# Local attention on one core: the residual's halves split around the biases, the projection moved between the two turns of probabilities

### What does this kernel compute?

```python
h = shift_token(x)                      # half of the channels come from the token before
q, k, v = split(h @ wqkv)               # 8 heads of 64
q = l2norm(q) * qs;  k = l2norm(k) * ks
q, k = rotary_xpos(q, k)
sim = (8 * q) @ k.T                     # window of 64 and the one before, masked
o = softmax(sim) @ v
x = x + o @ wo                          # projection and residual
```

### What was edited?

On the PE the output projection of a tile stands between the turns of the two halves of probabilities (which belong to different tiles, at lags 4 and 3). On ScalarE the copy of the weighted values, which the projection reads, stands before the squares. On VectorE the first half of the residual stands between maxima and biases, the second behind the biases. `add_x` does one half per call.

```diff
 PE, step:
-            for r in range(2):
-                if there(P_LAG[r]):
-                    turn_probs(*back(n, t, P_LAG[r]), r, there)
+            if there(P_LAG[0]):
+                turn_probs(*back(n, t, P_LAG[0]), 0, there)
             if there(OUT_LAG):
                 out_project(*back(n, t, OUT_LAG), there)
+            if there(P_LAG[1]):
+                turn_probs(*back(n, t, P_LAG[1]), 1, there)
 ACT, step:
+            if there(PV_LAG + 1):
+                keep_oT(*back(n, t, PV_LAG + 1))
             if there(QK_LAG):
                 squares(*back(n, t, QK_LAG))
-            if there(PV_LAG + 1):
-                keep_oT(*back(n, t, PV_LAG + 1))
 DVE:
-        def add_x(n, b, t):
+        def add_x(n, b, t, r):
             dve.wait_ge(wo_done.sem, wo_done.tile(n, t, 1))
             dve.wait_ge(h_ready.sem, h_ready.tile(n, min(t + 1, TT - 1), 1))
-            for r in range(2):
-                x = xs[64 * r:64 * r + 64, b, r + t * P:r + (t + 1) * P]
-                dve.tensor_tensor(x, ps[64 * r:64 * r + 64, BANK["out"], 0:P], x, ALU.add).then_inc(x_added.sem, 1)
+            x = xs[64 * r:64 * r + 64, b, r + t * P:r + (t + 1) * P]
+            dve.tensor_tensor(x, ps[64 * r:64 * r + 64, BANK["out"], 0:P], x, ALU.add).then_inc(x_added.sem, 1)
 DVE, step:
+            on, ot = back(n, t, OUT_LAG)
             if there(MAX_LAG):
                 maxima(*back(n, t, MAX_LAG))
+            if there(OUT_LAG):
+                add_x(on, b + (t - OUT_LAG) // TT, ot, 0)
+            if there(MAX_LAG):
                 biases(*back(n, t, MAX_LAG))
             if there(OUT_LAG):
-                on, ot = back(n, t, OUT_LAG)
-                add_x(on, b + (t - OUT_LAG) // TT, ot)
+                add_x(on, b + (t - OUT_LAG) // TT, ot, 1)
```

### What does the profiler show before the change?

How to read it: one execution, slowest core, us unless ns; L and a number is a source line. 1 busy time by engine, 2 the same in 40 slices (tenths; PEclk the granted TensorE clock), 3 DMA queues, 4 the chain that set the end, 5 groups by cost and what they waited for, 6 DMA issues and landing times.

```text
span 1155.5 us, 28201 instructions
## 1 busy us (share of the span) xinstructions
PE 1037.2 (90%) x8896; PEld 624.2 (54%) x8896; DVE 901.2 (78%) x1416; ACT 787.0 (68%) x2012; POOL 591.2 (51%) x541
## 2 busy tenths in 40 slices
PE   4899999999998969999999979986999999997995
PEld 2445455454553336666666665433666666666442
DVE  2658778778785687999999965656999999995785
ACT  3555665666665458999999974226999999996344
POOL 4001101011010377999999952118899999993222
PEclk9999999999999999999999999998999999998998
DMA  6000000000000011111111101010111111110001
GB/s 176 1 10 2 10 10 0 9 9 0 9 1 1 1 47 23 35 29 36 27 36 27 35 20 40 1 28 19 31 38 27 36 27 36 27 30 17 0 28 47
DMA packets 62066, 28.63 MB, mean 25 GB/s; under 512 B 41098, under 2 KB 52148, under 8 KB 62004
## 3 DMA queue, kind: packets, MB, share of 16 engines
q1 hardware_dynamic: 62004, 27.86, 11.3%
HBM read 8.82 MB, written 2.10 MB: 9 GB/s over the span
## 4 chain that ended last, share of the span: by engine, by line
PE 50%; issue 17%; DVE 16%; POOL 7%; ACT 4%; DMA 3%; SPq 1%; DVEq 1%; POOLq 1%; ACTq 0%
PE ps_b L1199 6%; PE ps_b L1347 6%; PE ps_a L412 5%; PE ps_a L391 4%; PE ps_a L415 4%; PE ps_a L402 4%; PE ps_b L1356 4%; PE ps_b L1269 3%; DVE b_ss L1534 3%; PE ps_b L1253 3%; PE ps_b L1294 3%; POOL b_qk L1134 3%; DVE a_nmax L712 3%; PE ps_a L378 2%; DVE b_rc L1527 2%
## 5 line engine op out<-in xcount | busy, mean ns | idle before, releaser
L1443 ACT ACTIVATE b_probs<-ps_b,b_bias,b_rn 128x128 f32<-128x128 f32 x512 | 226.4, 465 | 19.1 <-DVE b_bias L1548 19.1
L712 DVE TENSOR_REDUCE a_nmax<-ps_a 128x2 fp32r<-128x1024 f32 x128 | 156.1, 1219 | 83.6 <-PE ps_a L391 69.1
L600 ACT ACTIVATE a_probs<-ps_a 128x512 f32<-128x512 f32 x256 | 145.0, 601 | 98.3 <-PE ps_a L402 97.1
L1115 POOL TENSOR_TENSOR b_rn<-b_rn,b_mhalf 128x16 f32<-128x16 f32 x64 | 187.2, 2925 | 0.7 <-POOL b_rn L1110 0.7
L1560 DVE TENSOR_TENSOR b_probs<-b_probs,b_rden 128x512 f32<-128x512 f32 x128 | 145.4, 1175 | 2.2
L282 POOL TENSOR_TENSOR a_og<-a_outs,a_rden 128x512 f32<-128x512 f32 x16 | 20.4, 1277 | 245.1 <-DVE a_rden L759 245.1
L1199 PE MATMUL ps_b<-b_wqkv,b_hT 128*128 128x512 f32 x256 | 127.1, 621 | 5.4 <-DVE b_rs L1529 5.4
L1121 POOL TENSOR_TENSOR b_qk<-b_rc,b_rs 128x512 f32<-128x512 f32 x64 | 81.4, 1272 | 64.4 <-DVE b_rs L1529 64.3
L402 PE MATMUL ps_a<-a_qT,a_kT 97*128 97x512 f32 x256 | 108.6, 465 | 4.1 <-ACT a_probs L600 3.2
L1443 ACT ACTIVATION_READ_ACCUMULATOR b_probs<-ps_b,b_bias,b_rn 128x1 f32 x512 | 108.3, 211 | 0.0
L1127 POOL TENSOR_TENSOR b_qk<-b_rc,b_rs 128x512 f32<-128x512 f32 x64 | 107.0, 1672 | 0.0
(11 more groups left out here) (122 smaller groups left out, 2259.8 us busy)
## 6 DMA issues: line engine op xcount, KB each, us to landing
b_vmix<-b_v SPq DMA_DIRECT2D x128, 128.0 KB, 2.3
a_qT<-a_nmax SPq DMA_DIRECT2D x256, 0.5 KB, 2.0
a_xstage<-in_x SPq DMA_DIRECT2D x8, 256.0 KB, 2.8
out_x<-xtok SPq DMA_DIRECT2D x8, 256.0 KB, 2.3
b_wqkv<-in_wqkv SPq DMA_DIRECT2D x2, 768.0 KB, 5.9
c_w<-in_w SPq DMA_DIRECT2D x2, 341.0 KB
b_xpos<-in_xpos SPq DMA_DIRECT2D x1, 512.0 KB, 7.3
b_wo<-in_lwo SPq DMA_DIRECT2D x2, 256.0 KB, 5.9
```

Source lines behind the costliest of these rows:

```text
L600: act.activation(probs[:, h // G, h % G, t, :], ps[:, ST_BANK + i % NST, :], ACT.Exp, scale=SM_SCALE).then_inc(exp_ready.sem, 1)
L712: dve.tensor_reduce(nmax[:, h, 2 * half:2 * half + 2], ps[:, S_BANK:S_BANK + 2, :], AX_X, ALU.max, negate=True).then_inc(max_ready.sem, 1)
L1115: pool.tensor_tensor(rn[:, t, :], rn[:, t, :], mhalf[:], ALU.pow).then_inc(rn_link.sem, 1)
L1443: act.activation(probs[:, t % 2, e, :], ps[:, S_BANK + r, a * P:(a + 1) * P], ACT.Exp, scale=rn[:, t, h:h + 1], bias=bias[:, t % 2, e:e + ...
```

### How fast was the old version?

| | before |
|---|---|
| median of 3 runs | 1159.63 us |
| the profiled execution | 1157.34 us, its span 1155.5 us |
| PE busy in the span | 1037.2 us (90%) |
| DVE (VectorE) | 901.2 us (78%) |
| ACT (ScalarE) | 787.0 us (68%) |
| POOL (GpSimd) | 591.2 us (51%) |
| granted clock of TensorE, mean | 0.979 |
| stretch 896 to 913 us (17.00 us) | PE 15.96, DVE 15.97, ACT 15.55, POOL 15.65 us busy, granted clock 1.00 |

### What was predicted before the run?

The prediction took VectorE, with a ring through GpSimd, to set the 8.43 us step, and a new ring of 8.57 us to replace it. About 0.14 us over 50 to 56 steps gave 1159.6 + 7 = 1166.6 us; range 1151 to 1174.

### What happened to the run time?

Change in run time: +0.83%.

The changed kernel takes 1168.47 us (median of 6 runs, 1165.59 to 1172.88) against 1159.08 us for the kernel before (6 runs): a ratio of 1.0083, interval 1.0057 to 1.0108. It is 9.4 us slower.

A forecast was written before the change was run, and what follows sets the result against it.

The forecast's parts named there:

- Slower, 1166 us: Whole kernel: 1159.6 us plus 7 us of longer steps; slower by over 0.3% was given 0.59.
- a ring through the exponentials: PE and ScalarE, mask matmul to next mask matmul: 3.84 + 4.73 = 8.57 us, longer than the step of 8.43 us.
- The copy of turn 1: ScalarE: starts 0.77 us after its turn, at 3.36 us behind the mask matmul, with turn 1 at 2.6 us.
- from the end of the queries' copy to the mask matmul: ScalarE to PE, end of the ring: about 0.14 us for the semaphore.
- The first exponential: ScalarE: about 0.48 us after the copy of turn 1 starts, 3.84 us behind the mask matmul; before the change 3.33 us.
- the rest of the ring: First exponential to next mask matmul: 4.59 us to the end of the queries' copy plus about 0.14 us, 4.73 us.
- The slack of the old ring: Same ring in the kernel before: 0.4 us of slack.
- strongest rival: Ring closes faster, VectorE's filled gap decides: 0.2 us a step over 50 steps, about 1150 us; faster by over 0.3%: 0.24.
- 50 to 56 steady steps: Local attention, two layers: each of these steps grows by about 0.14 us, 7 us together.
- The step before: Steady local attention of the kernel before: 8.43 us for one tile on average, set by VectorE with a ring through GpSimd.
- The filled gap is worth over 0.2 us of VectorE: VectorE between maxima and biases: the 0.28 us gap is filled with half of the residual, 0.3 us.
- the forecast 8.15 us: VectorE: its own work in one step, with the gap filled, fits in about 8.15 us.

### Why was the prediction right, and which of its terms were off?

**The main cause.** The projection was put between the two turns of probabilities (turn 0 and turn 1, PE's transposes of the two halves), and turn 1 is a link of a ring, a chain of waits that comes back to the same instruction of the next step: scores, turn 0, projection, turn 1, ScalarE's copy of it, the eight exponentials, the copies of keys and queries, the next scores. That ring takes 8.56 us; the step was 8.41 us. The trace of the changed kernel shows it closed, over PE and ScalarE alone, and 59 steps that are longer by 0.14 us on average make 8.0 of the 9.7 us between the spans. Before, the queries' copy ended 0.50 us ahead of the next scores, 0.26 us more than the 0.24 us that this link takes where it is waited for; the first exponential has moved from 3.29 to 3.72 us behind the mask matmul that opens a step's scores, which is more than that slack. Two runs bend the ring: with half of the projection's matmuls left out of the changed kernel the step fell to 8.13 us and the kernel to 1141.6 us (the same cut in the kernel before moved the step from 8.41 to 8.39 us only), and with 0.16 us more in front of turn 1 (the copy that feeds the projection put behind the squares again) the step rose to 8.70 us and the kernel to 1176.6 us.

**"Slower, 1166 us": right, and 2.5 us short.** The measured 1168.47 us lies in the forecast range of 1151 to 1174 us. The forecast was that turn 1 and its copy would come behind the projection, that a ring through the exponentials would close on that, and that it would take 8.57 us; it measured 8.56.

**The terms of that ring were not all right.** The copy of turn 1 was put 0.77 us behind the start of the turn, from a row where ScalarE followed turn 0; it starts 0.64 us behind (906.34 to 906.98). And 0.14 us were given from the end of the queries' copy to the mask matmul, which the rows quoted for it don't show (there it is 0.57 us, 914.28 to 914.85, and not waited for); where it is waited for it took 0.24 (912.06 to 912.30). The first exponential so came at 3.72 us and not 3.84, and the rest of the ring took 4.84 us and not 4.73. The two errors, 0.12 us down and 0.11 us up, cancel, and that is luck: each is nearly as large as the 0.15 us that decided. With only the first of them the ring would have been 8.45 us against a step taken as 8.43, and the forecast nearly a tie. The slack of the old ring was put at 0.4 us and was 0.26. The forecast named as its strongest rival that turn and copy overlap more and the ring closes faster, for 1150 us; they did overlap more, by 0.12 us, but the ring didn't close faster.

**The number of steps was too small.** 0.14 us were multiplied by 50 to 56 steady steps; the longer ring acted in 59, since it closes nearly from the first steps of a layer. The step before was also taken as 8.43 us from one pair of steps and was 8.41 on average. Together these make 8.0 us where 7 were forecast, 1 us of the missing 2.5. In the profiles another 1.3 us lies ahead of the first mask matmul (411.45 against 412.73 us), where nothing was changed, and that part differed by up to 4 us between the profiled executions of the kernels here, so it is not put down to the change.

**"The filled gap is worth over 0.2 us of VectorE": right, but hidden.** The gap between maxima and biases was 0.28 us in every step. With half of the projection left out of the changed kernel VectorE ran without a wait at 8.13 us a step (1141.6 us), near the forecast 8.15, while the same cut in the kernel before left the step at 8.39 us (1153.8 us). The 8.13 us are an upper bound of VectorE's own need, as the shortened ring adds up to the same. With the residual undivided again and all else changed, the gap was back and the time didn't fall: 1171.4 us at 8.56 us a step. So the split neither cost nor gained anything here. The Trainium skill, "VectorE: DVE Perf Modes", "The DRAIN you can't avoid", says that a VectorE instruction that reads what the one before it wrote needs a semaphore, or an instruction between. No run here leaves that semaphore out; what the traces show is that the wait for it took 0.28 us before, and that an independent instruction fits into it.

**Relieving the busiest engine wasn't enough.** From 850 to 1000 us of the kernel before, VectorE was busy 141.25 of 150 us, PE 140.66, GpSimd 139.01, ScalarE 137.25. The Trainium skill, "Perfetto Trace Analysis", "Optimization Strategy", advises to look for the gaps on the most contended engine and for what ends them. By that rule the gap was well chosen, and the runs agree that VectorE set the step of 8.41 us, since half of the projection's matmuls less left it at 8.39; but the means by which it was filled lengthened a chain on two engines that were nearly as full.

**The other order of PE was no way out.** With both turns together again and the residual still split, the kernel took 1173.9 us, 8.66 us a step: the projection then starts 2.14 us behind the mask matmul, VectorE idles 0.63 us for it between maxima and biases, the first exponential comes 3.83 us behind the mask matmul and not 3.29, and the rotation and GpSimd's keys come late too. Two limits lie together there: the ring through biases, exponentials and queries' copy adds up to 8.65 us, and a chain through GpSimd's keys takes 17.33 us over two steps. An instruction that waits for a late producer is a poor filler.

### What carries over to other kernels?

Before you fill a gap on the busiest engine, write down the ring that each moved instruction stands in, from start to start, until it comes back to itself a step later, and compare its length with the step: here 0.15 us of excess decided, against 0.28 us of gap. An instruction moved forward on an in-order engine pushes back all behind it, so ask who waits for those; a turn of 0.5 us had eight exponentials behind it. Take the latencies of a ring from rows where the same link really is the one waited for: the link taken from another place was off by 0.13 us, nearly as much as the whole effect.

### What did the runs show of the hardware that was not expected?

- From the start of turn 1 (four transposes) to the start of ScalarE's copy of it it was 0.64 us in all 45 steady steps of the changed kernel, where ScalarE stood waiting for it (906.34 to 906.98; also 906.60 to 907.24 with the late copy of the weighted values). For turn 0 it was 0.69 to 0.77 us in both kernels (907.57 to 908.34 is the longest, 904.95 to 905.65 is 0.70), though ScalarE waited there too. Why they differ isn't shown.
- From the end of the queries' copy to the mask matmul that waited for it it was 0.24 us in the steady steps of the changed kernel (912.06 to 912.30), but 0.14 to 0.15 us in the last two steps of each layer of the kernel before (1048.96 to 1049.10). Why isn't shown.
- The granted clock of TensorE was 1.00, its level of 2.4 GHz, in the whole of 850 to 1000 us in both kernels. It was 0.79 on average in the stretch of 1048 to 1064 us in both, with pieces at the level of 1.2 GHz (0.50 from 1050 to 1052 us before, 0.53 after). Ahead of that PE had waited more than in the steady part: from 1040 to 1048 us it was busy 5.40 of 8 us in the kernel before, behind 6.88 of 8 in the 8 us before that, and 6.54 behind 7.87 in the kernel after. The kernel after is later, so its last step of scores falls into that stretch: its projection took 1.91 us there and not 1.06, and that step 10.11 us at a mean clock of 0.83, where it was 8.40 us at 1.00 before. With both turns together again that step took 8.37 us at 1.00, and with the residual undivided 10.06 us at 0.83: the length goes with the clock of the step. That the place of the projection has nothing to do with the clock isn't shown.
